# Three attention and feed-forward stages in one block: laying the second attention's first work between the last steps of the first

## The chip, the cores and the metric

The kernel runs on the 8 cores of one Trainium2 chip. The time is the device time, in microseconds, of the slowest core. The cores don't talk to each other: cores 2b and 2b+1 both read batch element b of four, the even one computes its first 640 tokens and the odd one the remaining 384, with what those need of earlier tokens.

## The reference

Four parts follow one another on x of shape (4, 1024, 128), with residual additions and layer norms between them. They work on tiles of 128 tokens.

1. **First attention** (16 heads of 8, over all 1024 tokens): q, k, v from linear layers, a rotary turn of q and k, `softmax(q k / sqrt(8)) v`, an output layer. Beside it a linear layer whose input and weight are rounded to a 6-bit grid in blocks of 32. Both are added to x, and the result is normed.
2. **Second attention** (16 heads of 64, causal and linear): `silu` of the q, k and v projections, q and k of unit length, values scaled by `beta = sigmoid(x Wb)`, a state per head that decays by a constant factor from token to token and adds `k v^T`, an output gated by two `sigmoid` gates, an RMS norm and an output layer.
3. **Six layers** of windowed attention (16 heads of 64, windows of 32 tokens) and a gated feed-forward layer with GELU.
4. The sum of the residual and of part 3 is stored.

## The kernel before, in words

`build` calls four functions: `l0_phase` (line 250 on) for part 1, `l1_attn_phase` for part 2, `l1_ffn_phase` for part 3 and `store_phase` for part 4. Each opens a block of its own (`nc.Block()`, lines 321, 941, 1394, 2165). A block holds one program for each engine, and at its end all engines meet in a barrier before the next block begins. Inside a block the order on an engine is written out by hand, and engines wait for each other only through semaphores.

There are two plans. Plan 0 (even cores) computes five tiles, 0 to 4. Plan 1 (odd cores) computes the outputs of tiles 5 to 7; its tiles 0 to 4 are "states" in part 2, which need only keys and values, and its part 3 begins at tile 3. All cores run one program, so every engine in every block goes through `by_plan` (line 93): it waits for the number of the plan, loads it into a register with `value_load`, and an If runs plan 0's instructions or jumps to plan 1's, which lie behind them. The instructions of a plan are unrolled.

**Part 1.** The set-up is common to both plans and ends at `by_plan`. Then, tile by tile of queries, TensorE multiplies scores, Vector takes maxima, Scalar takes exponents, and TensorE sums the values (`values(n, q, part)`, four groups q of four heads, two parts each). What comes after the values runs inside the next tile, one tile late: `keep_o` (Scalar), `turn_o` (TensorE), `divide` (Vector), `turn_out` (TensorE), `keep_out` (Scalar), `project` (TensorE), `residual` and `norm2` (Vector), `turn_xn2` (TensorE), `keep_xn2` (Scalar), and two copies on GpSimd into XA. For the last tile no later tile is there, and these steps stand by themselves at the end of the block.

**Part 2.** TensorE first multiplies all eight tiles with Wb (16 passes), and Scalar takes the sigmoid of all of them. Then, for each state tile n of plan 1, TensorE projects keys into the PSUM bank pair PB and values into PA, Scalar takes silu and the squares of the keys (`keep_kv`), Vector sums the squares and takes the inverse root in some 16 small steps (`sums`, `norms`), GpSimd scales the values, and TensorE adds the product of keys and values to the state in PC (`accumulate`). Arrays of keys, values and squares are double, so tile n waits for the product of tile n - 2. After the states come the output tiles, and each ends on Vector with `add_y`.

**Part 3** begins on Vector with a memset of half of kT (line 1922), which stands ahead of `by_plan`, and GpSimd clears the other half and more, also ahead of it. Then Vector makes four tables (line 1935) and rotates the first queries (lines 1945 and 1946), which TensorE has projected (line 1703). SP issues the loads of layer 1's weights and then those that spread V over windows.

**Part 4**: Scalar copies the two halves of each output tile out of XA (line 2172), TensorE turns the tile (2182), Vector adds it to X (2191), and SP stores it (2200).

Of the kernel before, what the change touches and what calls it, by code (L numbers as in the profile page):

```python
# [250 lines left out]
def l0_phase(nc, io, keep):  # L251
# [3 lines left out]
    with ExitStack() as ctx:  # L255
# [3 lines left out]

        wqkv = sb("wqkv0", [P, 3 * C])  # L260
        bqkv = sb("bqkv0", [P, 3 * C])
        wo = sb("wo0", [P, C])
# [13 lines left out]

# [3 lines left out]
        qkv = sb("qkv0", [P, 3 * C])  # L280
        t1, t2 = sb("ropea", [P, 2 * C]), sb("ropeb", [P, 2 * C])
        hi, mid = sb("hi", [P, 2 * C], BF16), sb("mid", [P, 2 * C], BF16)
        Ktok = sb("Ktok", [P, HEADS, SLOT], BF16)
        Qtok = sb("Qtok", [P, NT, HEADS, SLOT], BF16)

        kT = sb("kT0", [P, NCH, T], BF16)
        qTm = sb("qTm", [P, NCH, P], BF16)
        qTe = sb("qTe", [P, NCH, P], BF16)
# [4 lines left out]
        PT = sb("PT0", [P, RING, NT, P])  # L293
# [8 lines left out]

        pS = ps("pS", [P, BANKS, 512])
        pE = ps("pE", [P, BANKS, NT // 2, P])
# [3 lines left out]
        oh = pM[:].rearrange("p (h d) -> p h d", d=32)  # L308
        pP = pS[:, 0, 0:3 * C]
# [10 lines left out]
        s = {n: sem("l0_" + n) for n in names}  # L320
        block = ctx.enter_context(nc.Block())
# [93 lines left out]
        def _(act):  # L415
# [110 lines left out]
            def follow(plan):  # L526
                last = plan.queries - 1
                tables()
                keep_q(1)
                keep_qe(0)  # L530
                for i in range(plan.queries):
                    tile(i, last)
                keep_xn2(last - 1)
                keep_o(last)
                keep_out(last)
                keep_xn2(last)

            by_plan(act, keep, follow)

        @block.tensor  # L540
        def _(pe):
# [158 lines left out]
            def follow(plan):  # L700
# [27 lines left out]
            by_plan(pe, keep, follow)  # L728

# [23 lines left out]
        def _(dve):  # L753
# [125 lines left out]
            def follow(plan):  # L879

                ch.n = set_up
                last = plan.queries - 1
                for k in range(HEADS):
                    maximum(k)
                add_maxima(0, ch)
                for k in range(HEADS, HEADS + LEAD):
                    maximum(k)
                for i in range(plan.queries):
                    tile(i, last)
                divide(last, ch)  # L890
                residual(last, ch)
                for step in range(4):
                    norm2(last, ch, step)
                dve.wait_ge(s["xn2_turned"], plan.queries)

            by_plan(dve, keep, follow)


def l1_attn_phase(nc, io, keep):
# [3 lines left out]
    with ExitStack() as ctx:  # L903
# [36 lines left out]
        s = {n: sem("l1_" + n) for n in names}  # L940
        block = ctx.enter_context(nc.Block())
# [7 lines left out]
        def _(pool):  # L949
            pool.wait_ge(w_in, ATTN1_IN)  # L950

            def follow(plan):
                none, outs, _ = counts(plan)
                for n in range(none):
# [30 lines left out]
        def _(act):  # L985
            act.wait_ge(w_in, ATTN1_IN)

            def follow(plan):
                none, outs, _ = counts(plan)
                def keep(n, dst, ready, kept, func, bank=PB):  # L990
# [13 lines left out]
                def keep_qkv(m):  # L1004
# [4 lines left out]
                    keep(m, qs, "q_ready", "q_kept", ACT.Silu)  # L1009
                    if m > 0:  # L1010
# [10 lines left out]
                    square(n, ks, "k_kept", sqb, "sqk")  # L1021
                    if n > 0:

                        act.wait_ge(s["vp_ready"], n)
# [9 lines left out]
                def keep_kv(n):  # L1034
# [3 lines left out]
                    keep(n, twoK[n % 2], "k_ready", "k_kept", ACT.Silu)  # L1038
                    if n > 1:
                        act.wait_ge(s["r_ready"], n - 1)  # L1040
# [3 lines left out]
                    keep(n, twoV[n % 2], "v_ready", "v_kept", ACT.Silu, PA)  # L1044
# [6 lines left out]
                keep_qkv(0)  # L1051
                gates(0)
# [16 lines left out]
        def _(pe):  # L1069
# [3 lines left out]
            def follow(plan):  # L1073
                none, outs, shift = counts(plan)
                def project(m, n, k, bias, done, free, parts=(0, 1), bank=PB):
# [86 lines left out]
                if none:  # L1162

                    pe.wait_ge(s["st_zeroed"], 2)
                    pe.matmul(PC[:, 0, :], zeros[:, 0:P], zeros[:], start=True, stop=False, skip_group_check=True)
                for n in range(none):
                    project(n, n, 1, None, "k_ready", ("k_kept", n - 1) if n else None)
                    if n > 1:
                        accumulate(n - 2)
                    project(n, n, 2, None, "v_ready", ("v_kept", n - 1) if n else None, bank=PA)  # L1170
                project_q(0)
                if none > 1:
                    accumulate(none - 2)
                project_k(0)
                if none:
                    accumulate(none - 1)
                project_v(0)
                project_gates(0)
                for m in range(outs):
# [19 lines left out]
                    pe.wait_ge(s["vp_ready"], n + 1)  # L1199
                    for c in range(NCH):  # L1200
# [18 lines left out]
        def _(dve):  # L1219
            ch = Chain(dve, s["v_chain"])  # L1220
            dve.wait_ge(w_in, ATTN1_IN)
            for x in (St, zeros):
                dve.memset(x[:], 0.0).then_inc(s["st_zeroed"], 1)
            dve.wait_ge(s["st_zeroed"], 2)

            def follow(plan):
                none, outs, shift = counts(plan)

                ch.n = 0

# [12 lines left out]
                def norms(n):  # L1243
                    r = slice(0 if n >= none else HEADS, 2 * HEADS)
                    rsqrt_end(dve, ch, rr[:, r], ss[:, r], tn[:, r], tp[:, r])
                    dve.wait_ge(s["b_kept"], 1)
# [82 lines left out]
def l1_ffn_phase(nc, io, keep):  # L1329
# [7 lines left out]
    with ExitStack() as ctx:  # L1337
# [41 lines left out]
        s = {n: sem("f_" + n) for n in names}  # L1379

# [3 lines left out]
        s |= {n: sem("f_" + n) for n in in_halves}  # L1384
        FIRST = [{"q_squared": 1, "k_squared": 1},
# [8 lines left out]
        block = ctx.enter_context(nc.Block())  # L1394
# [14 lines left out]
        def _(sp):  # L1409
            def follow(plan):  # L1410
                steps, N, real, whole, i = view(plan)
                at = counting(plan)
                load_attn_weights(sp, io, keep, 1)
# [23 lines left out]
        def _(pool):  # L1437
            pool.memset(V[P - WINDOW:P, 1], 0.0).then_inc(s["zeroed"], 1)
            pool.wait_ge(s["zeroed"], 1)
            pool.memset(kT[D1:P, 0], 0.0).then_inc(s["zeroed"], 1)  # L1440
            pool.wait_ge(s["zeroed"], 2)
            pool.memset(kT[0:D1, 0, :, 0:WINDOW], 0.0).then_inc(s["zeroed"], 1)
            pool.wait_ge(s["zeroed"], 3)
            pool.memset(kT[D1:P, 1, :, 0:WINDOW], 0.0).then_inc(s["zeroed"], 1)
            pool.wait_ge(s["zeroed"], 4)

            def follow(plan):
                steps, N, real, whole, i = view(plan)
                at = counting(plan)
                ch = Chain(pool, s["p_chain"])  # L1450
# [75 lines left out]
        def _(act):  # L1526
            act.wait_ge(consts, FFN_IN)

            def follow(plan):
                steps, N, real, whole, i = view(plan)  # L1530
                at = counting(plan)

# [146 lines left out]
        def _(pe):  # L1679
            pe.wait_ge(consts, FFN_IN)  # L1680

            def follow(plan):
                steps, N, real, whole, i = view(plan)
                at = counting(plan)
                tile = lambda x, n: x[:, 1 + (steps[n][1] - plan.first) * P:1 + (steps[n][1] - plan.first + 1) * P]
# [471 lines left out]
def store_phase(nc, io, keep):  # L2157

    ident, X, XA = keep["ident"], keep["X"], keep["XA"]
    with ExitStack() as ctx:  # L2160
        sem = lambda n: ctx.enter_context(nc.semaphore(n))
        tile = ctx.enter_context(nc.sbuf_tensor("tile", [P, OWN, P], F32))
        turned = ctx.enter_context(nc.psum_tensor("turned", [P, OWN, 512], F32))
        copied, ready, added, stored = (sem(n) for n in ("z_copied", "z_ready", "z_added", "z_stored"))
        block = ctx.enter_context(nc.Block())

        @block.scalar
        def _(act):
            def follow(plan):
                for k, t in enumerate(plan.outs):  # L2170
                    for half in (0, 1):
                        act.activation(tile[halfrows(half), k, :], placed(XA, half, t - plan.first), ACT.Copy)\  # L2172
                           .then_inc(copied, 1)

            by_plan(act, keep, follow)
# [11 lines left out]
        def _(dve):  # L2187
            def follow(plan):
                for k, t in enumerate(plan.outs):
                    dve.wait_ge(ready, k + 1)  # L2190
                    dve.tensor_tensor(X[:, t, :], turned[:, k, 0:P], X[:, t, :], ALU.add).then_inc(added, 1)  # L2191
# [14 lines left out]
def build(nc, io):  # L2206
    with ExitStack() as ctx:
# [30 lines left out]
        keep["bparts"] = rows(keep["Wo"][:, 1].rearrange("p c n -> p (c n)")).rearrange("p (b n) -> p b n", b=2)  # L2238
        with ExitStack() as inner:
# [93 lines left out]
```

## Time and profile before

| what | value |
| --- | --- |
| median of 3 runs | 1072.27 us (1071.6 to 1092.26) |
| the profiled execution, all of it | 1072.84 us |
| its span on the slowest core, core 5 | 1071.0 us |
| spans of the odd cores 1, 3, 5, 7 | 1067.6, 1070.3, 1071.0, 1069.1 us |
| spans of the even cores 0, 2, 4, 6 | 1046.3, 1047.0, 1047.9, 1046.6 us |
| busy on core 5: TensorE, Vector, Scalar, GpSimd | 855.2, 841.3, 613.5, 337.4 us |
| granted clock of TensorE, mean of core 5 | 0.945 |

The profile is taken on the slowest core. The busy times are sums over the whole execution; where an engine waits at the seam of two stages can only be read from the rows in order of time. In those, a row gives start, duration, engine, line, operation, the names written and read, and the number of instructions merged in it; the brackets hold how long the engine was idle before it and what ended that. "issue" there means that the profile shows nothing that the engine waited for.

### The profile page before, as it was taken

How to read it: one execution, taken by the hardware profiler on the slowest of the kernel's cores; microseconds unless marked ns; L12 is line 12 of the kernel's file. 1: busy time of each engine (PE TensorE's matmuls, PEld its weight loads, DVE VectorE, ACT ScalarE, POOL GpSimd, SP SyncE). 2: the span in 40 equal slices, each digit the busy share in tenths (PEclk: the TensorE clock that was granted, in tenths of full speed). 3: DMA queues.
4: the chain of work that ended last, by engine and by line, in shares of the span. 5: the costliest groups of instructions: out<-in, count | busy, mean ns of one | idle time of the engine just before them, and what ended most of it. 6: DMA issues, size and time to landing. Idle time of an engine off the chain costs nothing. (4 is left out here: it accounts for less than half of the span.)

```text
span 1071.0 us, 24924 instructions; the slowest of 8 cores (1046.3 to 1071.0 us)
## 1 busy us (share of the span) xinstructions
PE 855.2 (80%) x9825; PEld 571.0 (53%) x9825; DVE 841.3 (79%) x1791; ACT 613.5 (57%) x1123; POOL 337.4 (31%) x610
## 2 busy tenths in 40 slices
PE   1768887878859888467989999789888898889874
PEld 0314655555644566235656666555565566555663
DVE  7978888889336686666889989779987988888862
ACT  1645777777826652144666666465665656666651
POOL 7068800000002321264234323424322333223410
PEclk9999999999969998688999999899999999999995
DMA  7500000000000000211211251043214311521110
GB/s 170 143 2 1 3 2 2 2 2 2 3 3 1 1 2 1 100 42 43 68 50 41 70 144 45 5 119 76 61 46 129 84 41 46 149 64 41 41 41 8
DMA packets 35253, 50.74 MB, mean 47 GB/s; under 512 B 6960, under 2 KB 19502, under 8 KB 34350
## 3 DMA queue, kind: packets, MB, share of 16 engines
q1 hardware_dynamic: 28358, 38.46, 14.7%
q10 hardware_dynamic: 6760, 10.48, 3.2%
q8 instruction: 84, 1.38, 0.5%
q14 instruction: 51, 0.42, 0.1%
HBM read 21.45 MB, written 0.20 MB: 20 GB/s over the span
## 5 line engine op out<-in xcount | busy, mean ns | idle before, releaser
L1703 PE MATMUL PR<-Wqkv,XA 128*128 128x512 f32 x320 | 181.3, 651 | 42.8 <-issue 12.8
L819 DVE TENSOR_REDUCE mxh<-pS 128x1 f32<-128x512 f32 x256 | 159.1, 682 | 21.7 <-PE pS L610 17.1
L513 ACT ACTIVATE PT<-pE 128x512 f32<-128x512 f32 x256 | 135.1, 604 | 36.1 <-PE pE L623 35.2
L1458 POOL TENSOR_TENSOR qc<-qc,t2q 128x512 f32<-128x512 f32 x52 | 65.1, 1272 | 275.6 <-DVE t2q L1946 269.5
L623 PE MATMUL pE<-qTe,kT 64*128 64x128 bf16 x1024 | 84.0, 225 | 7.5 <-ACT PT L513 7.1
L1703 PEld LDWEIGHTS PR<-Wqkv,XA 128*128 128x128 f32 x320 | 50.1, 196 | 69.9 <-issue 57.2
L1945 DVE TENSOR_TENSOR qc<-PR,t_cos_q 128x512 f32<-128x512 f32 x52 | 35.9, 691 | 46.8 <-ACT sqa L1539 31.8
L1458 POOL TENSOR_TENSOR kc<-kc,t2k 128x512 f32<-128x512 f32 x54 | 69.6, 1309 | 6.5 <-POOL rr L1482 6.4
L1579 ACT ACTIVATE E<-E 128x512 f32<-128x512 f32 x52 | 32.8, 630 | 66.4 <-DVE E L2015 66.4
L635 PE MATMUL pO<-PT,Vaug 128*9 128x128 f32 x2048 | 70.6, 282 | 0.0
L1569 ACT ACTIVATE kT<-PS 64x512 f32<-64x512 f32 x108 | 63.7, 590 | 5.3 <-PE PS L1719 2.4
L610 PE MATMUL pS<-kT,qTm 64*128 64x512 bf16 x128 | 48.8, 446 | 22.2 <-DVE mxh L819 16.8
L1774 PE MATMUL PO<-V,TP 128*32 128x128 f32 x1664 | 57.1, 278 | 11.0 <-POOL V L1492 7.2
L623 PEld LDWEIGHTS pE<-qTe,kT 64*128 64x128 bf16 x1024 | 57.9, 97 | 14.6 <-ACT PT L513 12.1
L1800 PE MATMUL PF<-xnT,W 128*128 128x128 f32 (+1 forms) x312 | 52.5, 309 | 12.6 <-ACT G L1595 8.3
L1774 PEld LDWEIGHTS PO<-V,TP 128*32 128x32 f32 x1664 | 42.9, 110 | 34.7 <-issue 26.6
L1559 ACT ACTIVATE qT<-PS 128x512 f32<-128x512 f32 x52 | 30.9, 595 | 50.5 <-PE PS L1719 50.5
L610 PE MATMUL pS<-kT,Ktok 64*128 64x512 bf16 x128 | 45.0, 420 | 16.7 <-DVE mxh L819 16.6
L409 POOL COPY XA<-XN 64x128 f32<-64x128 f32 x10 | 2.9, 286 | 174.0 <-ACT XN L502 173.7
L1785 PEld LDWEIGHTS PM<-oT,Wo 128*128 128x128 f32 x416 | 50.4, 192 | 11.9 <-issue 11.9
L1745 PE MATMUL PS<-kT,qT 128*32 128x128 f32 x1664 | 56.2, 276 | 0.0
L635 PEld LDWEIGHTS pO<-PT,Vaug 128*9 128x9 f32 x2048 | 51.1, 93 | 8.5 <-issue 1.8
(297 smaller groups left out, 2056.4 us busy)
## 6 DMA issues: line engine op xcount, KB each, us to landing
V<-V SPq DMA_DIRECT2D x156, 128.0 KB, 2.4
V<-V SPq DMA_DIRECT2D x104, 64.0 KB, 2.0
Wqkv<-in_L_ffn_Wqkv ACTq DMA_DIRECT2D x4, 1536.0 KB, 7.2
Wqkv<-in_L_ffn_Wqkv SPq DMA_DIRECT2D x2, 1536.0 KB, 9.0
Wo<-in_L_ffn_Wo ACTq DMA_DIRECT2D x4, 512.0 KB, 11.3
W<-in_L_ffn_W ACTq DMA_DIRECT2D x4, 341.0 KB
Wo<-in_L_ffn_Wo SPq DMA_DIRECT2D x2, 512.0 KB, 10.5
W<-in_L_ffn_W SPq DMA_DIRECT2D x2, 341.0 KB
```

What stands on the lines that cost most here:

```text
L513: act.activation(PT[:, (n * HEADS + h) % RING, 4 * part:4 * part + 4], pE[:, e % BANKS], ACT.Exp, scale=SCALE0).then_inc(s["exp_done"], 1)
L610: pe.matmul(pS[:, j % BANKS, :], twoQ[n % 2][r, h // 2, :], kT[r, h // 2, a * 512:a * 512 + 512], start=True, stop=True).then_inc(s["s_rea ...
L623: mm = pe.matmul(pE[:, e % BANKS, j % 4, :], kT[r, h // 2, j * P:j * P + P], qTe[r, h // 2, :], start=True, stop=True)
L635: mm = pe.matmul(pO[r:r + D0 + 1, q, :], Vaug[:, j, h, :], PT[:, (n * HEADS + h) % RING, j, :], start=(j == 0), stop=(j == NT - 1), skip_g ...
L819: dve.tensor_reduce(mxh[:, h, a:a + 1], pS[:, j % BANKS, :], AX_X, ALU.max).then_inc(s["max_done"], 1)
L1458: ins = pool.tensor_tensor(dst, dst, halves(t2[:])[:, :, e, :], ALU.add)
L1569: ins = act.activation(kT[r, a, 4 * h:4 * h + 4, WINDOW + P * u:WINDOW + P * u + P], chunks(PS[r, h, :]), ACT.Copy)
L1703: pe.matmul(PR[:, h, :], tile(XA, n), Wqkv[:, l % 2, c:c + 512], start=True, stop=True)\
L1745: mm = pe.matmul(PS[r:r + WINDOW, g, (c % 4) * P:(c % 4) * P + P], qT[:, c, r:r + WINDOW], kT[:, :, c, k:k + D1], start=False, stop=(c % 4 ...
L1774: mm = pe.matmul(PO[r:r + WINDOW, (c % 4) * P:(c % 4) * P + P], TP[:, c, r:r + WINDOW], V2[:, i[n] % 2, w, :, c, :], start=True, stop=True ...
L1785: mm = pe.matmul(yA, Wo[:, steps[n][0] % 2, c, :], oT[:, c, :], start=(c == 0), stop=(c == NCH - 1))
L1800: mm = pe.matmul(fwide[0:w, k, :], W1[:, steps[m][0] % 2, first + c:first + c + w], xnT[:], start=True, stop=True)
```

## The change

All four functions now use one block, which `build` opens. There is no barrier between the parts; waits on semaphores at the head of each part's program replace it. `by_plan` stays once per engine and part.

- `l0_phase` ends with the last `tile` call. The steps of the last tile go to the programs of the second attention, which call them through `keep["l0_act"]`, `keep["l0_pe"]` and `keep["l0_dve"]`.
- On TensorE the second attention begins with the last two parts of `values`, `turn_xn2` of the tile before the last, beta of all tiles but the last, and the first key projection. `turn_o`, `turn_out`, the first value projection, `project` and the zeros follow, then tile 1's projections, and then `turn_xn2` of the last tile and its beta. Values go to the bank pair PD in place of PA.
- On Scalar `keep_out` stands behind the first keys, and the last tile's `keep_xn2` behind the first values. On Vector `divide`, two memsets, `residual` and `norm2` stand ahead of the first `sums`.
- In part 3 the memsets of Vector and GpSimd move behind `by_plan` and behind the wait for the last `add_y`. The loads of layer 1's weights wait for three semaphores of the second attention and no longer for a barrier.
- In part 4 Scalar's copies are gone: TensorE turns each half of a tile straight from XA into one of two bank pairs.
- The order of some SBUF and PSUM arrays of part 1 changes, so that arrays that are still used don't share addresses with those of the next part.

```diff
-        block = ctx.enter_context(nc.Block())
+        s = keep["l0"] = {n: sem("l0_" + n) for n in names}
+        block = keep["block"]
...
                 for i in range(plan.queries):
                     tile(i, last)
-                for part in range(2):
-                    values(last, QUADS - 1, part)
-                turn_xn2(last - 1)
-                pe.wait_ge(s["xn2_kept"], last)
-                turn_o(last)
-                turn_out(last)
-                project(last)
-                turn_xn2(last)
-                pe.wait_ge(s["xn2_kept"], plan.queries)
...
     (second attention, Scalar)
+                l0_act["keep_o"](last)
+                l0_act["keep_xn2"](last - 1)
                 act.wait_ge(s["b_ready"], 1)
+                act.wait_ge(l0["s_ready"], 2 * HEADS * plan.queries)
-                act.activation(bt[:, 0:none + outs].rearrange("p n h -> p (n h)"), PD[:, 1, 0:(none + outs) * HEADS],
+                act.activation(bt[:, 0:last].rearrange("p n h -> p (n h)"), PD[:, 1, 0:last * HEADS],
                                ACT.Sigmoid).then_inc(s["b_kept"], 1)
...
     (second attention, TensorE)
+                def turn_back():
+                    l0_pe["turn_o"](last)
+                    l0_pe["turn_out"](last)
+                def last_inputs():
+                    l0_pe["turn_xn2"](last)
+                    pe.wait_ge(l0["xn2_kept"], last + 1)
+                    pe.matmul(PA[:, 0, 0:HEADS], XN[:, last, :], wb[:], start=True, stop=True).then_inc(s["b_ready"], 1)
-                for n in range(none + outs):
+                for part in range(2):
+                    l0_pe["values"](last, QUADS - 1, part)
+                l0_pe["turn_xn2"](last - 1)
+                pe.wait_ge(l0["xn2_kept"], last)
+                pe.wait_ge(l0["exp_done"], 2 * HEADS * plan.queries)
+                pe.wait_ge(l0["max_done"], 2 * HEADS * plan.queries)
+                for n in range(last):
                     mm = pe.matmul(PD[:, 1, n * HEADS:n * HEADS + HEADS], XN[:, n, :], wb[:], start=True, stop=True)
                 mm.then_inc(s["b_ready"], 1)
                 for n in range(none):
                     project(n, n, 1, None, "k_ready", ("k_kept", n - 1) if n else None)
+                    if n == 0:
+                        turn_back()
+                        pe.wait_ge(s["b_kept"], 1)
                     if n > 1:
                         accumulate(n - 2)
-                    project(n, n, 2, None, "v_ready", ("v_kept", n - 1) if n else None, bank=PA)
+                    project(n, n, 2, None, "v_ready", ("v_kept", n - 1) if n else None, bank=PD)
+                    if n == 0:
+                        l0_pe["project"](last)
+                        pe.wait_ge(s["st_zeroed"], 2)
+                        pe.matmul(PC[:, 0, :], zeros[:, 0:P], zeros[:], start=True, stop=False, skip_group_check=True)
+                    if n == 1:
+                        last_inputs()
...
     (second attention, Vector)
+                l0_dve["divide"](last, l0_ch)
+                for x in (St, zeros):
+                    dve.memset(x[:], 0.0).then_inc(s["st_zeroed"], 1)
+                l0_dve["residual"](last, l0_ch)
+                for step in range(4):
+                    l0_dve["norm2"](last, l0_ch, step)
...
     (part 3, Vector)
-            dve.memset(kT[0:D1, 1], 0.0).then_inc(s["zeroed_too"], 1)
             dve.wait_ge(consts, FFN_IN)
             def follow(plan):
+                dve.wait_ge(l1["y_kept"], len(plan.outs))
+                dve.memset(kT[0:D1, 1], 0.0).then_inc(s["zeroed_too"], 1)
...
     (part 4, TensorE and Vector)
-                    pe.wait_ge(copied, 2 * k + 2)
-                    pe.transpose(turned[:, k, 0:P], tile[:, k, :], ident[:]).then_inc(ready, 1)
+                    pe.wait_ge(f["xa_kept"], plan.before[plan.steps.index((DEPTH - 1, t, True))] + 1)
+                    if k > 1:
+                        pe.wait_ge(added, k - 1)
+                    for half in (0, 1):
+                        r = halfrows(half)
+                        mm = pe.transpose(place(k)[:, half], placed(XA, half, t - plan.first), ident[r, r])
+                    mm.then_inc(ready, 1)
```

## Rows read from the trace of the kernel before

**Rows 1.** Spans and mean granted clock of all cores.
```profile
core 0: 1046.3 us, clock 0.952
...
core 5: 1071.0 us, clock 0.945
```
**Rows 2.** Timeline of core 5 at the first seam, one engine after another.
```profile
296.93 2.06 ACT L513 ACTIVATE PT<-pE 128x512 f32<-128x512 f32 x4 [1.04 <-PE pE L623]
...
302.06 0.59 ACT L492 ACTIVATE xn<-pO 128x512 f32<-128x512 f32 x1
...
297.91 3.68 PE L635 MATMUL pO<-PT,Vaug 128*9 128x128 f32 x128
...
305.74 0.63 PE L655 MATMUL pM<-wdT,xn 128*128 128x128 f32 x2
...
316.72 3.59 PE L1160 MATMUL PD<-wb,XN 128*128 128x16 f32 x16 [5.87 <-issue]
...
320.78 3.78 PE L1081 MATMUL PB<-W,XN 128*128 128x512 f32 x4
...
326.30 1.88 PE L1081 MATMUL PB<-W,XN 128*128 128x512 f32 x4
...
332.37 1.15 PE L1119 MATMUL PC<-vp,ks 128*64 128x64 f32 x32 [0.76 <-POOL vp L961]
...
309.99 0.34 DVE L750 TENSOR_SCALAR xn<-xn,mv,rs 128x128 f32<-128x128 f32 x1
...
326.32 1.22 DVE L1238 TENSOR_REDUCE ss<-sqb 128x16 f32<-128x1024 f32 x1 [12.66 <-ACT sqb L1002]
```
**Rows 3.** Timeline at the end of part 1's set-up: five of core 5, two of core 0.
```profile
58.76 1.02 ACT L449 ACTIVATE kT<-pM 128x1024 bf16<-128x1024 bf16 x1 [0.34 <-PE pM L565]
62.15 0.22 ACT L455 ACTIVATE neA<-alog 128x16 f32<-128x16 f32 x1 [2.36 <-issue]
...
62.70 0.16 DVE L812 TENSOR_SCALAR neAF<-neAF 128x8 f32<-128x8 f32 x1
...
64.17 1.03 PE L610 MATMUL pS<-kT,qTm 64*128 64x512 bf16 x3 [5.45 <-issue]
...
66.58 1.89 DVE L819 TENSOR_REDUCE mxh<-pS 128x1 f32<-128x512 f32 x3 [3.72 <-issue]
...
58.08 1.02 ACT L449 ACTIVATE kT<-pM 128x1024 bf16<-128x1024 bf16 x1 [0.33 <-PE pM L565]
59.00 0.21 ACT L455 ACTIVATE neA<-alog 128x16 f32<-128x16 f32 x1
```
**Rows 4.** Core 5: stretch, length, busy (count) of five engines, granted clock, DMA share, GB/s.
```profile
301.60:320.78 19.18, 7.15 (x29) 5.37 (x29) 5.08 (x21) 3.18 (x8) 1.15 (x4) 0.57 0.01 3
62.00:64.00 2.00, 0.00 (x0) 0.00 (x0) 0.30 (x2) 1.42 (x6) 1.75 (x4) 1.00 0.01 4
428.00:434.80 6.80, 0.00 (x0) 0.00 (x0) 6.36 (x16) 1.06 (x1) 0.00 (x0) 0.69 0.00 0
```
**Rows 5.** Timeline of Vector on core 5 at the second seam.
```profile
441.39 0.29 DVE L1263 TENSOR_TENSOR X<-PD,X 128x128 f32<-128x128 f32 x1 [6.61 <-PE PD L1140]
443.15 4.54 DVE L1922 MEMSET kT<- 64x5376 f32 x1 [1.47 <-issue]
447.61 0.42 DVE L1935 TENSOR_TENSOR t_cos_q<-cos_q,qk_scales 128x320 f32<-128x320 f32 x1
...
449.27 0.69 DVE L1945 TENSOR_TENSOR qc<-PR,t_cos_q 128x512 f32<-128x512 f32 x1
```
**Rows 6.** Timeline of core 5 at the third seam, Vector, Scalar and SP.
```profile
1064.30 0.71 DVE L2054 SCALAR_TENSOR_TENSOR XA<-PF,ffn_cols,XB 64x128 f32<-64x128 f32 x2 [1.74 <-PE PF L1818]
...
1066.23 1.97 ACT L2172 ACTIVATE tile<-XA 64x128 f32<-64x128 f32 x6 [6.27 <-PEq L1337]
...
1067.75 1.66 SPq L2200 DMA_DIRECT2D out<-X  x3
...
1068.76 0.29 DVE L2191 TENSOR_TENSOR X<-turned,X 128x128 f32<-128x128 f32 x1 [0.37 <-PE turned L2182]
```

More of the change, by code:

```diff
@@ L889, in follow @@
                     tile(i, last)
[L890 to L894, printed above, removed]
+                reached[plan.first] = ch.n
+            reached = {}
             by_plan(dve, keep, follow)
+            keep["l0_dve"] = {"divide": divide, "residual": residual, "norm2": norm2, "ch": ch, "reached": reached}
 def l1_attn_phase(nc, io, keep):
@@ L939, in l1_attn_phase @@
                  "y_ready", "y_kept", "st_zeroed"]
-        s = {n: sem("l1_" + n) for n in names}
-        block = ctx.enter_context(nc.Block())
+        s = keep["l1"] = {n: sem("l1_" + n) for n in names}
+        l0 = keep["l0"]
+        l0_act, l0_pe, l0_dve = keep["l0_act"], keep["l0_pe"], keep["l0_dve"]
+        block = keep["block"]
         def counts(plan):
@@ L985, in _ @@
         def _(act):
-            act.wait_ge(w_in, ATTN1_IN)
             def follow(plan):
                 none, outs, _ = counts(plan)
+                last = plan.queries - 1
                 def keep(n, dst, ready, kept, func, bank=PB):
@@ L1038, in keep_kv @@
                     keep(n, twoK[n % 2], "k_ready", "k_kept", ACT.Silu)
+                    if n == 0:
+                        l0_act["keep_out"](last)
                     if n > 1:
@@ L1074, in follow @@
                 none, outs, shift = counts(plan)
+                last = plan.queries - 1
                 def project(m, n, k, bias, done, free, parts=(0, 1), bank=PB):
@@ L1173, in follow @@
                     accumulate(none - 2)
+                if not none:
+                    turn_back()
                 project_k(0)
@@ L1176, in follow @@
                     accumulate(none - 1)
+                else:
+                    l0_pe["project"](last)
                 project_v(0)
+                if not none:
+                    last_inputs()
                 project_gates(0)
@@ L1229, in follow @@
                 ch.n = 0
+                last, l0_ch = plan.queries - 1, l0_dve["ch"]
+                l0_ch.n = l0_dve["reached"][plan.first]
+                l0_dve["divide"](last, l0_ch)
[4 more added lines that the diff above has]
+                    l0_dve["norm2"](last, l0_ch, step)
+                dve.wait_ge(l0["t_set"], 2)
+                dve.wait_ge(s["st_zeroed"], 2)
                 def sums(n):
@@ L1412, in follow @@
                 at = counting(plan)
+                outs = len(plan.outs)
+                sp.wait_ge(l1["g_ready"], 2 * outs)
+                sp.wait_ge(l1["qd_ready"], outs)
+                sp.wait_ge(l1["w_ready"], 2 * outs)
                 load_attn_weights(sp, io, keep, 1)
@@ L1437, in _ @@
         def _(pool):
[L1438 to L1445, printed above, removed]
             def follow(plan):
@@ L1449, in follow @@
                 at = counting(plan)
+                pool.wait_ge(l1["y_kept"], len(plan.outs))
+                pool.memset(V[P - WINDOW:P, 1], 0.0).then_inc(s["zeroed"], 1)
+                pool.wait_ge(s["zeroed"], 1)
+                pool.memset(kT[D1:P, 0], 0.0).then_inc(s["zeroed"], 1)
+                pool.wait_ge(s["zeroed"], 2)
+                pool.memset(kT[0:D1, 0, :, 0:WINDOW], 0.0).then_inc(s["zeroed"], 1)
+                pool.wait_ge(s["zeroed"], 3)
+                pool.memset(kT[D1:P, 1, :, 0:WINDOW], 0.0).then_inc(s["zeroed"], 1)
+                pool.wait_ge(s["zeroed"], 4)
                 ch = Chain(pool, s["p_chain"])
@@ L2157, in store_phase @@
 def store_phase(nc, io, keep):
-    ident, X, XA = keep["ident"], keep["X"], keep["XA"]
+    ident, X, XA, f = keep["ident"], keep["X"], keep["XA"], keep["ffn"]
     with ExitStack() as ctx:
         sem = lambda n: ctx.enter_context(nc.semaphore(n))
[L2162 to L2175, printed above, removed]
+        turned = ctx.enter_context(nc.psum_tensor("turned", [P, 2, 2, 512], F32))
+        ready, added, stored = (sem(n) for n in ("z_ready", "z_added", "z_stored"))
+        place = lambda k: turned[:, k % 2, :, 0:C // 2]
+        block = keep["block"]
         @block.tensor
@@ L2190, in follow @@
                     dve.wait_ge(ready, k + 1)
-                    dve.tensor_tensor(X[:, t, :], turned[:, k, 0:P], X[:, t, :], ALU.add).then_inc(added, 1)
+                    x = X[:, t, :].rearrange("p (a c) -> p a c", a=2)
+                    dve.tensor_tensor(x, place(k), x, ALU.add).then_inc(added, 1)
             by_plan(dve, keep, follow)
```

69 lines of the change are left out of this document (42 added, 27 removed).

## The prediction

> **What bounds the kernel now.** I read the span of each core first. The odd cores, which run the second plan, end 21 us or more after the even ones: core 0 spans 1046.3 us, core 5 spans 1071.0 us [rows 1]. So only the odd cores set the time, everything below is core 5, and what the change does to the first plan is free as long as it costs less than 24 us. The profiled execution took 1072.84 us for that span of 1071.0 us; the median of the three runs shown is 1072.27 us, 0.57 us less. The sum is made against 1072.84.
>
> Next the timeline around the places where one block ends and the next begins, since the page's busy shares are averages over stages. Core 5 has three such seams.
>
> At the first seam [rows 2] a serial tail can be read. Scalar's last exponent ends at 298.99 (296.93 plus 2.06). TensorE's last run of value matmuls (four parts of 0.92 us, 3.68 in all) ends at 301.59. Then one tile goes alone through copy (302.06), turning, division, projection (ends 306.37), residual and norm on Vector (ends 310.33), and a last transpose and copy. The block closes, and TensorE's first matmul of the second attention starts at 316.72. The 16 beta passes take 3.59 us, and the first key projection starts at 320.78. It costs 3.78 us where the same four passes cost 1.88 us later. From the last values to the first key projection 19.2 us pass, in which TensorE is busy for 7.15 at a mean granted clock of 0.57 [rows 4].
>
> What matters behind the seam is the chain of the five state tiles. Vector's first sum of squares starts at 326.32, and TensorE's first state product starts at 332.37, released by GpSimd's scaled values. From there on each product waits for a copy, a square, 16 small Vector steps and GpSimd's multiply, so a faster TensorE gives nothing there. The measure of a gain at this seam is how far the 326.32 moves.
>
> **What a jump costs.** Dropping the block's barrier does not drop the branch: by_plan still loads the plan's number and, on the odd cores, jumps over the whole program of the first plan. The trace has this branch once inside a block, at the end of the first attention's set-up [rows 3]. On core 5 Scalar issues its last copy at 58.76 and its next work starts at 62.15, 3.4 us later. TensorE may jump when that copy is done (59.78) and starts at 64.17: 4.4 us. Vector's last set-up operation starts at 62.70 and ends at 62.86, and the next starts at 66.58: 3.7 us. On core 0, where the branch falls through, Scalar goes from the copy at 58.08 to the next work at 59.00, hidden by the copy itself. So the price is the jump to distant code, not the load of the number. The Trainium skill (Runtime: NRT & Kernel Launch, Instruction fetch mechanics) says that a taken branch to a target outside the prefetched window waits for a fetch of the target page; by that rule the jumps stay in the changed kernel, and the rows of the two cores agree.
>
> **The first seam, step by step.** The changed TensorE leaves its first program after two of the four parts, at 297.91 + 1.84 = 299.75. It pays the jump, 4.4, and resumes at 304.1. Two parts of values are left: 1.84 us at full clock, 3.7 at the low one. In 4.4 us of idling the granted clock may fall to the lower of its two levels (1.2 GHz, 0.50 in the rows): in the 6.8 us from 428.0, without one matmul, its mean is 0.69, so it fell after some 2.6 us; yet from 62 to 64, inside the 5.5 us of idling at the set-up's end, it stood at 1.00 [rows 4]. I take the low level, because the work behind this seam shows it (3.78 against 1.88 us), so 307.8. Scalar copies (0.59) and then copies the tile before, with a quarter of the columns: 308.8. Scalar's own jump ends by 298.99 + 3.4 = 302.4, and Vector's is over by a like time, so both are covered by the wait for these values; without that cover they would cost up to 3.7. Seven tiles of beta are 14 passes at 3.59/16 = 0.22: 3.1, so 311.9. The first key projection: before, the low level lasted from the start of beta to the end of this projection, 316.72 to 324.56, or 7.8 us of work; from 304.1 that would be 311.9, so 1.9 us: 313.8. Then turn, divide, turn, copy and project, which took from 302.65 to 306.37, 3.7 us; the value projection (1.88) lies between and covers about 0.9 of copies, so 4.7: 318.5. Residual and norm take 310.33 - 306.37 = 4.0: 322.5. Only then does Vector reach the first sum of squares, because its queue is in order; keys are projected and squared by then. 322.6 against 326.32 is **3.7 us gained**. Vector's two memsets, under 1 us each by their columns (kT's 5376 take 4.54 us [rows 5]), fall into its wait for the projection. Scalar too goes in order: its copy of the last tile's norm, at about 323, stands ahead of the keys of the second tile, so these reach their squares at about 326; Vector is through with the first tile's sums by then, and from here on both are late together. The last tile's beta is not read until the outputs.
>
> The bounds: all at full clock, 306.0, 306.9, 308.5, 310.4, 315.1, 319.1, a gain of 7.2. All at the low level, 307.8, 308.8, 311.9, 315.7, 322.3, 326.3, a gain of nothing.
>
> **The second seam** [rows 5]. Vector's last add starts at 441.39 and ends at 441.68. Before, Vector then began the memset of kT at 443.15 and made its jump while that memset ran for 4.54 us: the first table follows at 447.61 with no gap, and the first rotation starts at 449.27. The change puts the same memset behind the jump. So it starts at 441.68 + 3.7 = 445.4, and the rotation 2.2 us later than before, or by starts (441.39 + 3.88) 2.1 later. I take **2.1 us lost**. TensorE pays its jump in parallel: it starts about 441.4 + 4.4 = 445.8, ends four passes at the low level (3.78) at 449.6, and the rotation at 451.4 does not wait for it. GpSimd's own memsets wait for the same add as before and gate nothing in this stretch. Bounds: if Vector's jump were free, 1.3 gained; if it cost what TensorE's costs, 4.4, a loss of 2.9. The loads of the next layer's weights move ahead of the seam on the SP queue, behind three waits that the last output tile's gates and scores meet; nothing stands behind them in that queue until the first layer's V. I cost them at nothing. The moved cover is the whole point here: a memset hid a jump, and now nothing does.
>
> **The third seam** [rows 6]. Vector's last update ends at 1065.01. Before, Scalar started six copies at 1066.23, and Vector's last add ended at 1069.05. The copies go away; TensorE turns the two halves straight from XA and can do the first two tiles while Vector works. Scalar's 1.22 us from 1065.01 held a barrier and its branch over a very short program, so Vector's branch costs at most that: adds at 1066.2, 1066.5, and the third, after its turn, at about 1067.1, ending at 1067.4, 1.65 earlier. Three stores are issued in 1.66 us, and the span ended 1.95 after the last add; the third store can hardly leave before 1067.7, against about 1068.86, so **1.2 us gained**. Bounds: 2.0 gained, or 0.6 lost if this jump too cost 3.7.
>
> PSUM and SBUF addresses move but no operation grows; I cost that at nothing, with the clock's own scatter (core 1 spans 1067.6 us where core 5 spans 1071.0, the same program) as its bound.
>
> **Sum:** -3.7 + 2.1 - 1.2 = -2.8, so 1072.84 - 2.8 = **1070.0 us**. Without the loss at the second seam it would be 1066.6.
>
> **Rivals.** *The clock stays up.* TensorE does not fall to the low level in its 4.4 us, as around 62. Gain 7.2 at the first seam: -7.2 + 2.1 - 1.2 = -6.3, 1066.5 us. For it: the 1.00 from 62 to 64 [rows 4], and TensorE was dense until the jump. Against: the fall after 428.0 in the same rows.
>
> *The seams are what they seem.* All of the 19.2 us but TensorE's own 7.15 come back at the first seam, and the jumps hide: 12 + 1.3 + 2.0 = 15, 1057.5 us. Against it is that Vector's queue holds the sums behind the last tile's norm, which the rewriting leaves in place.
>
> *The jump eats it: slower than before.* Its place is TensorE's jump ahead of the last two parts of values, and its price that everything of the last tile comes later with the clock low throughout: gain nothing, and a jump longer by 1.5 (the block entry at 316.72 had idled 5.9) loses 1.5. Then +1.5 + 2.1 - 1.2 = +2.4, 1075.2 us. It decides from the point where Vector's first sum of squares starts later than 325.4, that is where the first seam gives less than 0.9. For it: the low level behind this seam [rows 2, 4]. Against: the work after the jump is denser than it was.
>
> **How the numbers follow.** My forecast has a chance of 0.47, the clock that stays up 0.23, the large gain 0.08, slower 0.19, and 0.03 is left for what I don't see. The range runs from 1063 (the clock up and the second seam half hidden: -6.3 - 1.5, and 2 of scatter) to 1075 (the slower rival): it leaves out the large gain and the far end of the slower one. A measurement of this kernel can tell about 2% from no change, 21 us, and no case reaches it: faster 0.03, within 2% 0.96, slower 0.01.
>
> **What would show it.** In the profile after: TensorE idle for 4 to 5 us in the middle of the last values; the first sum of squares at 319 to 326; the kT memset of Vector about 3.7 us behind its last add; no Scalar work at the end and the last add near 2.4 us after the last update. I am wrong if Vector's jump is short where nothing hides it, or if the first sum of squares starts before 319.

## The result and the profile after

The changed kernel takes 1070.28 us (median; before 1072.07 on the same chips, 20 runs each). The ratio of the two is 0.9981, 95% interval 0.9973 to 0.9989: 2.0 us faster, a change clear of the scatter of these runs and far inside 2%. The forecast was 1070.0, a change of -2.8 us. Executions disturbed by a slower state of the chip are left out of every ratio and every mean over executions here.

A single span doesn't tell where 2 us come from, so I cut the span of each odd core at five events and took the mean of cores 1, 3, 5 and 7 of the profiled execution. The events: the end of Scalar's last exponent; the start of Vector's first sum of squares; the end of its last add of the second attention; the start of its first rotation; the end of its last update of XA. The kernel before and the first three experiments stand in the same table, all in us.

| stretch | before | changed | memset first | steps before the jump | one branch | changed, again |
| --- | --- | --- | --- | --- | --- | --- |
| start to last exponent | 298.8 | 298.4 | 299.0 | 297.9 | 297.5 | 297.0 |
| to first sum | 26.9 | 22.2 | 23.5 | 19.1 | 16.3 | 22.8 |
| to last add | 115.5 | 117.2 | 117.2 | 117.7 | 117.4 | 117.3 |
| to first rotation | 7.6 | 10.6 | 7.5 | 10.5 | 7.4 | 10.5 |
| to last update | 614.8 | 614.3 | 616.1 | 615.8 | 617.5 | 613.8 |
| to the end | 6.0 | 3.4 | 3.4 | 3.4 | 4.1 | 3.4 |
| span, mean of the four | 1069.5 | 1066.1 | 1066.6 | 1064.4 | 1060.2 | 1064.8 |

Timeline of core 5 of the changed kernel at the first seam: TensorE, then Vector, in the columns of the rows shown before. They answer to [rows 2].

```profile
300.22 1.93 PE L631 MATMUL pO<-PT,Vaug 128*9 128x128 f32 x64
306.41 3.50 PE L631 MATMUL pO<-PT,Vaug 128*9 128x128 f32 x64 [4.26 <-issue]
...
310.80 1.74 PE L1182 MATMUL PD<-wb,XN 128*128 128x16 f32 x14 [0.64 <-ACT XN L501]
312.38 3.09 PE L1086 MATMUL PB<-W,XN 128*128 128x512 f32 x4
...
329.75 1.67 PE L1124 MATMUL PC<-vp,ks 128*64 128x64 f32 x32 [2.96 <-POOL vp L951]
331.35 3.07 PE L1086 MATMUL PD<-W,XN 128*128 128x512 f32 x4
...
323.68 1.22 DVE L1278 TENSOR_REDUCE ss<-sqb 128x16 f32<-128x1024 f32 x1
```

The four parts of values, one run of 3.68 us before, are now cut in two, and between them TensorE stands for 4.26 us with "issue" as the reason: it waits for no engine. The second half runs at the low level: 3.50 us where the first takes 1.93. Vector's first sum has no idle time before it, since it follows the last tile's norm in Vector's queue. And the first state product waits 2.96 us for GpSimd, where it waited 0.76.

Timeline at the second seam, Vector, TensorE and GpSimd, against [rows 5]:

```profile
440.75 0.29 DVE L1303 TENSOR_TENSOR X<-PD,X 128x128 f32<-128x128 f32 x1 [6.96 <-PE PD L1145]
445.38 4.54 DVE L1979 MEMSET kT<- 64x5376 f32 x1 [4.34 <-issue]
449.84 0.42 DVE L1987 TENSOR_TENSOR t_cos_q<-cos_q,qk_scales 128x320 f32<-128x320 f32 x1
...
451.49 0.69 DVE L1997 TENSOR_TENSOR qc<-PR,t_cos_q 128x512 f32<-128x512 f32 x1
...
436.93 3.78 PE L1145 MATMUL PD<-wo,oT 128*128 128x128 f32 x16 [1.11 <-ACT oT L988]
441.75 3.75 PE L1754 MATMUL PR<-Wqkv,XA 128*128 128x512 f32 x4 [1.04 <-DVE X L1303]
...
441.10 0.95 POOL L1489 MEMSET V<- 32x1024 f32 x1 [29.28 <-DVE X L1303]
```

Vector's memset now has 4.34 us of idle time in front of it, 1.47 before (4.34 to 4.59 on the four odd cores). TensorE and GpSimd start 0.71 and 0.06 us after the add's end; so at this seam only Vector pays.

Timeline at the third seam, all engines but GpSimd, against [rows 6]:

```profile
1063.92 0.48 PE L2233 MATMUL turned<-ident,XA 64*128 64x64 f32 x4
1064.03 0.72 DVE L2106 SCALAR_TENSOR_TENSOR XA<-PF,ffn_cols,XB 64x128 f32<-64x128 f32 x2 [1.74 <-PE PF L1869]
1064.89 0.49 DVE L2244 TENSOR_TENSOR X<-turned,X 128x128 f32<-128x128 f32 x2
1065.21 1.30 SPq L2253 DMA_DIRECT2D out<-X  x3
...
1065.73 0.29 DVE L2244 TENSOR_TENSOR X<-turned,X 128x128 f32<-128x128 f32 x1 [0.36 <-PE turned L2233]
```

The first two tiles are turned before the last update is done, Vector goes on 0.14 us after it, and its last add ends at 1066.02, 1.3 us behind the update (4.0 before).

TensorE's granted clock in six stretches of the changed kernel (the number ahead of the DMA share; columns as in [rows 4]):

```profile
302.30:306.30 4.00, 0.00 (x0) 0.00 (x0) 0.00 (x0) 0.00 (x0) 0.00 (x0) 0.99 0.04 8
306.40:310.00 3.60, 3.59 (x65) 2.45 (x65) 0.00 (x0) 0.02 (x1) 0.00 (x0) 0.55 0.02 5
310.00:312.40 2.40, 1.76 (x16) 1.60 (x15) 0.00 (x0) 2.03 (x3) 0.57 (x2) 1.00 0.02 7
312.40:315.40 3.00, 3.00 (x7) 1.15 (x7) 0.00 (x0) 2.15 (x3) 0.00 (x0) 0.61 0.00 0
329.70:335.00 5.30, 5.25 (x38) 3.23 (x39) 3.37 (x15) 3.18 (x5) 1.90 (x1) 0.68 0.00 0
```

The clock does not simply stay low behind the jump: it is still up while TensorE stands, low for the values, up for beta, and low again for most of the first key projection.

### The profile page after: what moved, and what is told of

It reads as the page before. It is cut to its first block, busy times and chain, and to the rows that moved or that the text cites. A ratio compares the mean times of both kernels' runs of the same rounds, so it can differ in the third digit from the quotient of the medians.

```text
span 1068.1 us, 24892 instructions; the slowest of 8 cores (1041.5 to 1068.1 us)
## 1 busy us (share of the span) xinstructions
PE 851.5 (80%) x9828; PEld 567.9 (53%) x9828; DVE 842.0 (79%) x1791; ACT 611.5 (57%) x1118; POOL 337.4 (32%) x610
## 3 DMA queue, kind: packets, MB, share of 16 engines
q1 hardware_dynamic: 28358, 38.46, 14.2%
## 4 chain that ended last, share of the span: by engine, by line
DVE 50%; PE 26%; issue 10%; ACT 9%; POOL 2%; DMA 1%; SPq 0%; DVEq 0%; ACTq 0%; POOLq 0%
DVE mxh L808 7%; PE pO L631 4%; PE pS L606 3%; DVE kc L1997 3%; DVE ss L2014 3%; DVE qc L1997 3%; DVE mx L2066 3%; DVE t2k L1998 3%; ACT sqb L1587 3%; PE PR L1754 3%; DVE qc L2046 3%; DVE den L2072 3%; DVE kc L2051 3%; PE PF L1869 2%; ACT sqa L1587 2%
## 5 line engine op out<-in xcount | busy, mean ns | idle before, releaser
L1754 PE MATMUL PR<-Wqkv,XA 128*128 128x512 f32 x320 | 179.4, 645 | 45.3 <-ACT sqa L1587 15.9
L1754 PEld LDWEIGHTS PR<-Wqkv,XA 128*128 128x128 f32 x320 | 49.7, 195 | 73.8 <-issue 59.7
```

The costliest lines, as they stand in the source:

```text
L1754: pe.matmul(PR[:, h, :], tile(XA, n), Wqkv[:, l % 2, c:c + 512], start=True, stop=True)\
```

## The experiments

Four kernels ran on one chip, the changed kernel among them. The theory was that a jump to distant code costs Vector 4.3 us where nothing covers it and TensorE the same in the midst of the last values. The rivals say that something else holds the path, or that the fetch is paid with or without a jump.

**1. Vector's memset ahead of the branch again.**

```diff
                 add_y(outs - 1)
+                dve.wait_ge(s["y_kept"], outs)
             by_plan(dve, keep, follow)
...
+            dve.memset(kT[0:D1, 1], 0.0).then_inc(s["zeroed_too"], 1)
             dve.wait_ge(consts, FFN_IN)
             def follow(plan):
-                dve.wait_ge(l1["y_kept"], len(plan.outs))
-                dve.memset(kT[0:D1, 1], 0.0).then_inc(s["zeroed_too"], 1)
```

> The changed kernel with one edit: Vector's memset of kT at the second seam stands ahead of the branch again (behind a wait for the last add of the second attention), and everything else stays. Theory (an uncovered jump of Vector costs 4.3 us there): the memset starts within 0.3 us of the last add's end, the jump runs under it, and the first rotation starts about 6.3 us after that end, where it starts 10.5 us after it in the changed kernel and 7.6 before. The time falls by 4.2 us, to about 1066. Rival (the first feed-forward step is held by TensorE or GpSimd, so what Vector gains is waited away): rotation earlier, but less than 1 us in the time, about 1070.

Measured: 1070.89 us, ratio to before 0.9988 (0.9974 to 1.0002); the changed kernel had 1069.36 on the same chip. Vector on core 5:

```profile
437.92 0.29 DVE L1303 TENSOR_TENSOR X<-PD,X 128x128 f32<-128x128 f32 x1 [6.96 <-PE PD L1145]
439.61 4.54 DVE L1974 MEMSET kT<- 64x5376 f32 x1 [1.40 <-issue]
...
445.73 0.69 DVE L1997 TENSOR_TENSOR qc<-PR,t_cos_q 128x512 f32<-128x512 f32 x1
```

At the seam the jump's part of the theory holds: 7.5 us from the last add to the first rotation on all four odd cores, 10.5 in the changed kernel on this chip, so 3.0 us are the uncovered jump. The other 1.2 us that I expected did not come, because the memset starts 1.40 us after the add though neither a barrier nor a jump stands between them; what holds it is open. The gain did not reach the time, as the rival said, but not by the rival's way: the whole rotation came 3 us sooner. It was given back later. From the first rotation to the last update the four cores took 618.5, 614.0, 613.0 and 618.7 us; in the two profiles of the changed kernel 612.9 to 616.6. Four bad cores are not the whole of it: over all executions on this chip, profiled or not, the odd cores span 1065.7 us on the mean here (8 executions, with a standard deviation of 1.1) and 1064.6 in the changed kernel (9, with 0.6). I come back to that below.

**2. The last tile's steps on TensorE ahead of the jump.**

```diff
     (first attention, TensorE: before its by_plan ends)
                     tile(i, last)
+                for part in range(2):
+                    values(last, QUADS - 1, part)
+                turn_xn2(last - 1)
+                pe.wait_ge(s["xn2_kept"], last)
+                turn_o(last)
+                turn_out(last)
+                project(last)
...
     (second attention, TensorE: these calls removed; Scalar: keep_out ahead of the sigmoid)
```

> The changed kernel with TensorE's work of the last tile (last values, both turns, projection) put back ahead of its branch, and Scalar's copies in that order; beta, first keys and first values stay behind the branch. Theory (TensorE's jump, 4.3 us in the midst of the last values, lies on the path to the first sum of squares): now Vector's residual and norm run under the jump, and the sum starts 19 to 20.6 us after the last exponent, against 22.4 in the changed kernel; 2 to 3 us less in all, about 1067.5. With beta and the first keys at full clock up to 5 us less. Rival (the jump is covered by what the first keys wait for, and the serial chain of the last tile sets the path): the sum starts no earlier than 22 us after the last exponent, 1070 or more.

Measured: 1069.01 us, ratio 0.9973 (0.9958 to 0.9988), against 0.9976 for the changed kernel. TensorE and Vector on core 5, whose last exponent ends at 300.72:

```profile
299.63 3.68 PE L631 MATMUL pO<-PT,Vaug 128*9 128x128 f32 x128
...
306.83 0.39 PE L651 MATMUL pM<-wdT,xn 128*128 128x128 f32 x2
310.74 3.14 PE L1182 MATMUL PD<-wb,XN 128*128 128x16 f32 x14 [3.52 <-issue]
313.72 3.76 PE L1090 MATMUL PB<-W,XN 128*128 128x512 f32 x4
...
319.69 1.22 DVE L1272 TENSOR_REDUCE ss<-sqb 128x16 f32<-128x1024 f32 x1 [8.53 <-ACT sqb L999]
```

The values are whole again, the jump has moved behind the projection (3.52 us of "issue"), and the first sum starts 19.0 to 19.2 us after the last exponent on the four odd cores, 3.2 less than in the first profile of the changed kernel and 3.8 less than in the second. So that jump was on the path to the first sum. Now the path is another: the sum waits 8.5 us for the first keys, which TensorE projects at the low level (3.76). Its second tile is later in turn (its sum of squares follows the first one by 6.1 to 7.1 us, in the other kernels by 3.9): from the first sum to the last add 115.5 us before, 117.7 here. The mean span is 1.7 us under the first profile of the changed kernel and 0.5 under the second, and the times (1067.5 expected, 1069.01 measured, 1069.36 in the changed kernel) don't separate; in the time this experiment proves nothing.

**3. One branch for each engine.**

```diff
 def by_plan(eng, keep, program):
-    eng.wait_ge(keep["part_in"], 16)
-    ...
+    keep.setdefault("programs", {}).setdefault(id(eng), []).append(program)
...
+def run_all(eng, keep):
+    def program(plan):
+        for p in keep["programs"][id(eng)]:
+            p(plan)
+    eng.wait_ge(keep["part_in"], 16)
+    part = eng.value_load(keep["part"][0:1, 0:1], min_val=0, max_val=1)
+    with eng.If(part == 0):
+        program(PLANS[0])
+    with eng.Else():
+        program(PLANS[1])
```

(Waits for inputs that stood ahead of `by_plan` move into the programs.)

> The changed kernel with one branch for each engine, behind the set-up of the first attention, in place of one for each part: the four programs of a plan stand behind one another, so no engine jumps at a seam. Orders within each engine are otherwise those of the changed kernel. Theory (jumps to distant code are the price of both seams): TensorE goes on with the last values at once, the first sum of squares starts about 16 us after the last exponent (22.4 in the changed kernel), and Vector's memset follows the last add at once, so the first rotation starts about 6.3 us after it. 6.4 + 4.2 = 10.6 us less, about 1060. Rival (the fetch of code that is merely new costs the same as a jump): 1069 to 1071.

Measured: 1064.15 us, ratio to before 0.9929 (0.9906 to 0.9953). TensorE, Vector, again TensorE, and Vector at the second seam, on core 5:

```profile
298.48 3.68 PE L640 MATMUL pO<-PT,Vaug 128*9 128x128 f32 x128
302.09 0.33 PE L664 MATMUL pM<-ident,xn 128*128 128x128 f32 x1
303.05 1.74 PE L1190 MATMUL PD<-wb,XN 128*128 128x16 f32 x14 [0.63 <-ACT XN L510]
304.63 3.66 PE L1094 MATMUL PB<-W,XN 128*128 128x512 f32 x4
...
315.88 1.21 DVE L1286 TENSOR_REDUCE ss<-sqb 128x16 f32<-128x1024 f32 x1
...
322.02 1.98 PE L1132 MATMUL PC<-vp,ks 128*64 128x64 f32 x32 [2.83 <-POOL vp L960]
323.93 2.57 PE L1094 MATMUL PD<-W,XN 128*128 128x512 f32 x4
...
432.75 0.29 DVE L1311 TENSOR_TENSOR X<-PD,X 128x128 f32<-128x128 f32 x1 [6.96 <-PE PD L1153]
434.28 4.54 DVE L1984 MEMSET kT<- 64x5376 f32 x1 [1.25 <-issue]
...
440.40 0.69 DVE L2002 TENSOR_TENSOR qc<-PR,t_cos_q 128x512 f32<-128x512 f32 x1
```

TensorE has no gap of "issue" left at the first seam, and Vector's idle time ahead of its memset is 1.25 us, close to the 1.40 of experiment 1. The first sum comes 16.3 us after the last exponent on all four cores (16 expected, 22.2 and 22.8 in the two profiles of the changed kernel), and the rotation 7.4 after the add (6.3 expected). This is the best kernel of the study, some 8 us below before and 5 below the changed kernel on the same chip, with the same work in the same order on every engine. What stood at the seams went away with the branches, and code that is merely new did not cost it. The experiment takes away the load of the plan's number together with the jump; that the load is not the price is read from the third seam of the changed kernel, where Vector does both, with only the few instructions of plan 0's store to jump over, and shows 0.14 us of idle time behind an update of 0.36.

It fell short of 1060 by 4 us; of the 10.6 us that I expected against the changed kernel 5.2 came. Of what is missing 3 to 4 us are in the long stretch of part 3, 617.5 us against 613.8 to 614.3 of the changed kernel, 1 is the start of the memset, and on two of the cores the end takes 4.7 and 5.1 us in place of 3.3, which I cannot explain from the profile.

The even cores gained more than the odd ones: over all executions on this chip they span 1032.2 us on the mean, 1041.6 in the changed kernel. Plan 0 enters its program without a jump, but leaves each one over the code of plan 1. TensorE in the last values and Vector ahead of its memset, on core 0 of the changed kernel:

```profile
215.83 2.89 PE L631 MATMUL pO<-PT,Vaug 128*9 128x128 f32 x64 [3.52 <-issue]
...
381.62 4.54 DVE L1979 MEMSET kT<- 64x5376 f32 x1 [4.76 <-issue]
```

In this experiment core 0's values are whole (3.68 us) and its memset has 1.25 us of idle time. So both plans paid.

**4. The changed kernel again.**

> The changed kernel itself, on the chip of the other three, to read them against. Both theories: 1 to 3 us less than before, about 1070.

Measured: 1069.36 us, ratio 0.9976 (0.9958 to 0.9994), which agrees with the 0.9981 of the first time.

**What was read across all six profiles, without a kernel for it.** Two stretches give back what the seams gain, and both go with TensorE's clock.

The first is the chain of state tiles. In the changed kernel the first state product follows the first sum by 6.06 us as before (6.05), but the second one by 12.38 (10.76) on core 5. Between the two starts TensorE has no idle time. It works through the first product, a value projection and a key projection (1.88 us in both kernels), and the first two of these take 1.67 + 3.07 us in place of 1.15 + 1.98, which is the low level in the 0.68 above. In all kernels in which TensorE stood 2.8 to 3.0 us ahead of that product (the changed one twice, experiments 1 and 3), the two together took 4.5 to 5.8 us; in the two in which it stood 0.8 us or less (before, experiment 2), 3.1; this holds on each of the 24 odd cores. In the changed kernel and its repetition the last add is 1.8 us later after the first sum than before. That the stand brings the low level is read from this going together; no kernel tests it.

The second is the start of part 3. Granted clock on TensorE in two stretches of 40 us, counted from about the first rotation, in experiment 1, for core 5 (613.0 us from there to the last update) and core 7 (618.7):

```profile
core 5: us, PE busy (x), PEclk, DMA share, GB/s
445.50:485.50 40.00, 23.56 (x150) 0.73 0.11 27
485.50:525.50 40.00, 36.48 (x434) 1.00 0.22 54
...
core 7: us, PE busy (x), PEclk, DMA share, GB/s
448.80:488.80 40.00, 23.25 (x146) 0.73 0.11 27
488.80:528.80 40.00, 36.66 (x400) 0.93 0.21 54
```

The slower core has a second spell at the low level, some 40 us after its last add, that lasts beyond the stretch in which the other is already up. Read in steps of 4 us, all odd cores with 618 us or more in this stretch (1 and 7 of experiment 1, 1 of experiment 2, 1 and 5 of experiment 3) have such a long spell, but so has core 7 of the changed kernel with 616.6, and core 3 of experiment 2 with 615.1; its length differs between cores that run the same instructions. The spell is a part of the loss: counted from the first rotation, Vector's first update of XA ends after 82.1 us on core 5 and 84.7 on core 7, so 2.6 of the 5.7 us are lost by then, and more low spells on core 7, some 100 and 280 us after the rotation, go with the rest.

Over the whole stretch the relation is closer. I worked out the time at the low level between the first rotation and the last update from the mean granted clock, with 1.00 and 0.50 as the levels. On the 24 odd cores of the six profiles it is 46 to 63 us, and the length of the stretch follows it (correlation 0.97) with 0.36 us for each us at the low level: 46 to 51 us on the cores that take less than 614.3 us, 61 to 63 on those that take 618 or more. So what part 3 gives back goes with the clock. Why a kernel with an earlier rotation should have more low spells is open. Idle matmuls that keep TensorE busy in both places would test both readings; no such kernel was run.

## Why the prediction was right, and where not

The time, the sign and the range came out, and in part by luck. The change was forecast at -2.8 us and measured at -2.0; the times meet at 1070 because the sum started from 1072.84, one execution, where the median before is 1072.07. The sum had three terms, 3.7, 2.1 and 1.2 us. They measured 4.7, 3.0 and 2.6, and a fourth, which it left at nothing, measured 1.8 the other way.

- **TensorE's jump in the middle of the last values**: forecast 4.4 us, measured 4.26 (4.0 to 4.4 over the odd cores of both profiles). Shown, by its disappearance in experiment 3.
- **The first sum of squares**: forecast 3.7 us earlier, measured 4.95 on core 5 counted from the last exponent (27.33 to 22.38), 4.7 on the mean. Of the three levels of the clock two were guessed wrongly: the values ran at the low level as forecast (3.50), beta at the full one (1.74 for 3.1), the key projection mostly at the low one (3.09 for 1.9). The errors of the last two nearly cancel, which is luck. What is left of the 1.2 us too much came about half by the end of the key projection (14.2 us after the last exponent, 14.8 forecast) and half in the turns and the projection behind it (4.1 for 4.7). That it is Vector's queue, with the norm ahead of the sums, that sets the start is borne out by its row, which has no idle time.
- **The state chain behind it**: the forecast let the gain of the first sum pass through unchanged ("from here on both are late together"). That step failed. The chain took back 1.8 us, in the low-level work behind TensorE's stand of 2.96 us. TensorE's speed had been read as worth nothing in this chain, but between its first and its second product TensorE has no idle time, and there its speed counts.
- **The second seam**: forecast a loss of 2.1 us, measured 3.0 (7.58 to 10.62). The mechanism was right, and experiment 1 shows it; the term mis-sized is the idle time ahead of the memset, 3.7 us from [rows 3], where the changed kernel has 4.34 to 4.59. Only 3.0 of this is the jump, by experiment 1. The other 1.4 is there without one, so the bound "if Vector's jump were free, 1.3 gained" was wrong too: with the jump covered the rotation comes 7.5 us after the add, where it came after 7.6. TensorE's jump there was forecast to end at 445.8, 4.4 us after its last matmul was fed; its next matmul started at 441.75. Its last 16 matmuls take 3.78 us and are handed over ahead of time, so the jump most likely ran under them. That is argued from the rows, not tested.
- **The third seam**: forecast a gain of 1.2 us, measured 2.6. The term that was mis-sized is Vector's branch, set at 1.2 us from Scalar's 1.22 in [rows 6]. Vector stood 0.14 us, which takes 1.1 us more off the last add than forecast. The stores give back 0.1 us of the gain and not 0.45; they go out in 1.30 us, 1.66 before.
- **The rivals.** The clock that stays up did not come (0.55 in the values), though it did stay up through the stand itself: 0.99 in 4.0 us without a matmul. The large gain did not come, for the reason given: Vector's order. The jump that eats the gain did not come either; the first sum would have had to move by less than 0.9 us.
- **Slips in the working, without effect on the sum.** "Without the loss at the second seam" the time would be 1067.9; the 1066.6 given there also counts the 1.3 us gained with a free jump. The smallest distance between an odd and an even core before is 19.7 us (1067.6 and 1047.9), not 21.

In sum, on the mean of the four odd cores: -4.7, +1.8, +3.0, -0.5 in part 3, -2.6 at the end and -0.4 ahead of all seams, together -3.4 us in the two profiled executions, against a forecast of -2.8 and -2.0 over the runs.

The Trainium skill (Runtime: NRT & Kernel Launch, Instruction fetch mechanics) says that a taken branch to a target outside the current window of pages waits until the target page is fetched. The traces agree: TensorE stands 3.5 to 4.4 us at the far jumps that nothing covered, and not at all where the one branch of experiment 3 let the code run on; Vector's rotation comes 3.0 us sooner without its jump.

## What to carry to other kernels

Merging blocks removes a barrier but not the branch: ask of each branch what its engine has in hand while the distant code is fetched, and keep a long instruction (a memset, a batch of matmuls) just ahead of it. If all parts stand in one block anyway, branch once per engine and let the parts follow one another; here that alone was worth more than the whole rest of the change. And measure a gain at a seam again at the end of the next stage: here a stand of 3 us that cost TensorE no work went with a low clock right behind it, and the next stage was 1.8 us longer.

## What the runs showed of the hardware

- At a jump to far code TensorE stood 3.5 to 4.4 us, as "issue" in the rows. Vector stood 4.3 to 4.6 us on the odd cores, of which 3.0 went away with the jump. Its rows name "issue" on some cores and TensorE's first projection of part 3 (L1754) on others; but the code has no such wait, and in experiment 1 the memset starts at 439.61, in the midst of that projection (438.84 to 442.59).
- The branch over the short programs of the store showed 0.14 us at the third seam, 0.03 without a branch in experiment 3.
- The granted clock stood at 0.99 through 4.0 us without one matmul and went to 0.55 in the 3.6 us of dense matmuls after it; so the low level showed behind the stand, not in it.
- Cores with the same instructions differ by up to 5.7 us in one stretch of part 3 (613.0 and 618.7), with a low spell of different length at its start.
- Vector's memset of kT starts 1.47 us after the last add with a barrier, 1.40 with a covered jump and 1.25 with no branch at all. The cause is open. In all three kernels GpSimd's memset of V (0.95 us) ends 0.2 to 0.4 us before it; whether that holds Vector was not tested.
